# Gathering the split-precision matmuls of a linear-attention step into one stretch behind the inter-chunk term

## What was changed

In every attention step the projection, the values, and both feature products are put in one stretch, and this stretch stands behind the inter-chunk term and ahead of the masked values. Before, projection and the first feature product stood ahead of the inter-chunk term, the second feature product behind the masked values, and the values behind the output projection. The values product gets a wait for `yt_done` of the step before, since it shares its bank with the transposed `y`. The other engines' programs are not changed.

```diff
+                if attends and i > 0:
+                    pe.wait_ge(st_done, g * (NCHUNK - 1) + i)
+                    for h in range(HG):
+                        nc.tensor.matmul(OUT[:, h * EV:(h + 1) * EV], phi[:, u, 0, h, c * P:(c + 1) * P],
+                                         state[:, i % 2, h, :], start=(h == 0), stop=False, skip_group_check=True)
+
                 if i < 0:
                     if g == 0 and i == -PROJ_AHEAD:
                         pe.wait_ge(xlo_done, 1)
                     if g == 0 and i == -PROJ_AHEAD + 1:
                         pe.wait_ge(xlo_done, NU)
+                if ahead(g, i, PROJ_AHEAD, slots):
                     project()
-                    if ahead(g, i, FEAT_AHEAD, slots):
-                        values()
-                elif ahead(g, i, PROJ_AHEAD, slots):
-                    project()
+                if ahead(g, i, FEAT_AHEAD, slots):
+                    if i > 0:
+                        pe.wait_ge(yt_done, n)
+                    values()
 
                 if ahead(g, i, FEAT_AHEAD, slots):
                     if i == -FEAT_AHEAD:
                         pe.wait_ge(wf_split, 1)
                     feature(0)
-
-                if attends and i > 0:
-                    pe.wait_ge(st_done, g * (NCHUNK - 1) + i)
-                    for h in range(HG):
-                        nc.tensor.matmul(OUT[:, h * EV:(h + 1) * EV], phi[:, u, 0, h, c * P:(c + 1) * P],
-                                         state[:, i % 2, h, :], start=(h == 0), stop=False, skip_group_check=True)
+                    feature(1)
 
                 if attends:
                     pe.wait_ge(masked, n + 1)
...
                     last.then_inc(outp_ready, 1)
-
-                if ahead(g, i, FEAT_AHEAD, slots):
-                    feature(1)
 
                 if attends and i < NCHUNK - 1:
...
                 if attends and i > 0:
                     output(g, i - 1, STATE)
 
-                if i >= 0 and ahead(g, i, FEAT_AHEAD, slots):
-                    values()
                 if attends:
                     pe.wait_ge(y_done, n + 1)
```

## The computation

```python
def _favor_plus(x, W):
    sq = 0.5 * jnp.sum(x * x, axis=-1, keepdims=True)
    return jnp.exp(x @ W - sq) * INV_SQRT_NF

q, k, v = (heads(Wq), heads(Wk), heads(Wv))
qp = _favor_plus(q, W_feat)
kp = _favor_plus(k, W_feat)
# causal scan over tokens t:
#   S += k_t v_t^T;  z += k_t;  y_t = (q_t S) / (q_t z + EPS)
y = _causal_linear_attention(qp, kp, v)
return y.transpose(0, 2, 1, 3).reshape(Bb, Tt, H * HD) @ Wo
```

## The kernel as it stood

| what | value |
|---|---|
| time, median of 3 runs | 620.82 us (620.49 to 623.05) |
| profiled execution, span from first to last instruction | 621.1 us |
| mean granted TensorE clock in it | 0.990 |
| PE busy | 588.7 us, 95% of the span |
| ACT busy | 453.7 us, 73% |
| DVE busy | 337.3 us, 54% |
| POOL busy | 247.6 us, 40% |
| chain that ended last, by engine | PE 80%, DVE 8%, ACT 7% |

### Its profile

The page is one execution under the profiler, slowest core; times in us unless marked ns, Lnnn a source line. Parts: engine busy times, 40 slices in busy tenths (PEclk is TensorE's granted clock), DMA queues, the critical chain, the costliest instruction groups (busy, mean ns, idle before and its releaser), DMA issues.

```text
span 621.1 us, 12594 instructions
## 1 busy us (share of the span) xinstructions
PE 588.7 (95%) x4250; PEld 538.0 (87%) x4251; DVE 337.3 (54%) x848; ACT 453.7 (73%) x901; POOL 247.6 (40%) x231
## 2 busy tenths in 40 slices
PE   3999999999999999989999999799999999999996
PEld 2789899998878888869999999699999989898896
DVE  7856776554224555554455445344455445767754
ACT  4978778886526666668888888688888878877742
POOL 5246544667700000003433334233433335676654
PEclk9889999999999999999999999899999999999999
DMA  4107210002411122110000000000000000100102
GB/s 140 51 2 286 88 39 10 18 18 91 164 32 55 55 59 59 55 52 2 2 1 2 14 14 2 2 1 2 0 1 1 1 1 18 27 26 18 27 26 68
DMA packets 24587, 23.77 MB, mean 38 GB/s; under 512 B 3286, under 2 KB 20826, under 8 KB 24154
## 3 DMA queue, kind: packets, MB, share of 16 engines
q1 hardware_dynamic: 22490, 18.90, 9.6%
q0 software_dynamic: 2048, 4.20, 2.3%
HBM read 14.83 MB, written 8.26 MB: 37 GB/s over the span
## 4 chain that ended last, share of the span: by engine, by line
PE 80%; DVE 8%; ACT 7%; issue 2%; DMA 2%; POOL 1%; DVEq 0%; SPq 0%; ACTq 0%
PE bank L529 10%; PE bank L531 9%; PE bank L530 9%; PE bank L554 8%; PE bank L631 8%; PE bank L641 7%; PE bank L623 6%; PE bank L781 6%; PE bank L661 4%; PE bank L562 4%; PE bank L759 3%; PE bank L725 2%; DVE e_lo L1009 2%; ACT e_hi L855 2%; PE bank L653 2%
## 5 line engine op out<-in xcount | busy, mean ns | idle before, releaser
L446 POOL TENSOR_TENSOR e_lo<-e_b,e_hi 64x512 fp32r<-64x512 f32 x122 | 155.6, 1275 | 336.3 <-ACT e_hi L850 310.3
L1009 DVE TENSOR_TENSOR e_lo<-bank,e_hi 64x512 fp32r<-64x512 f32 x128 | 88.1, 688 | 28.4 <-ACT e_hi L855 27.3
L1023 DVE TENSOR_SCALAR den<-bank 128x4 f32<-128x4 f32 x64 | 10.4, 162 | 144.3 <-PE bank L631 144.3
L833 ACT ACTIVATE area<-bank 128x512 f32<-128x512 f32 x128 | 70.1, 596 | 7.1 <-PE bank L531 5.5
L554 PE MATMUL bank<-area 128*128 128x128 f32 x512 | 69.9, 280 | 4.9 <-issue 3.1
L631 PE MATMUL bank<-v,small 128*128 128x65 f32 x512 | 67.9, 276 | 4.1 <-DVE small L998 4.1
L855 ACT CAST e_hi<-bank 64x512 fp32r<-64x512 f32 x116 | 67.4, 581 | 2.1
L554 PEld LDWEIGHTS bank<-area 128*128 128x128 f32 x512 | 63.4, 195 | 5.6 <-issue 4.0
L631 PEld LDWEIGHTS bank<-v,small 128*128 128x128 f32 x512 | 62.5, 192 | 5.6 <-DVE small L998 5.1
L623 PEld LDWEIGHTS bank<-small,area 128*128 128x128 f32 x480 | 62.6, 191 | 5.1
L641 PEld LDWEIGHTS bank<-v,small 128*128 128x128 f32 x480 | 62.6, 191 | 4.9
(11 more groups left out here) (178 smaller groups left out, 1247.6 us busy)
## 6 DMA issues: line engine op xcount, KB each, us to landing
x_ring<-x_slots SPq DMA_DIRECT2D x39, 64.0 KB, 1.8
y_slots<-y_ring SPq DMA_DIRECT2D x39, 64.0 KB, 1.5
e_raw<-L_ffn_We SPq DMA_DIRECT2D x8, 256.0 KB, 3.8
x_slots<-be_bd SPq DMA_DIRECT2D x2, 1024.0 KB, 5.6
e_b<-L_ffn_be SPq DMA_DIRECT2D x1, 2048.0 KB, 9.2
x_sb<-L_attn_x SPq DMA_DIRECT2D x4, 256.0 KB, 4.4
out<-x_sb SPq DMA_DIRECT2D x3, 256.0 KB, 2.3
w_raw<-L_attn_Wq SPq DMA_DIRECT2D x4, 128.0 KB, 2.1
```

The lines of the kernel that those rows point to most:

```text
L446: return nc.gpsimd.tensor_tensor(stack_lo[rows, s, h, :], squares[rows, s, :], stack_hi[rows, s, h, :].bitcast(F32), ALU.subtract)
L833: nc.scalar.activation(phi[:, u, b // 2, b % 2 * 2 + h, :], FEAT[h][:, :], ACT.Exp).then_inc(phi_done, 1)
L1009: last = nc.vector.tensor_tensor(stack_lo[rows, s, h, :], proj_bank(i)[rows, :], stack_hi[rows, s, h, :].bitcast(F32), ALU.subtract)
```

## A guess before measuring

The prediction took TensorE's matmul stream, about 7.1 us a step, to bound the kernel before, and a loop through the state after. It summed 620.8 - 11 (fewer split-precision entries) + 28 (late state) = 638 us, 8 times in 10 between 622 and 646.

## On the chip

The edit cost 5.9% of the run time.

The changed kernel takes 658.38 us (median; 657.03 to 658.9) against 620.7 us before, a ratio of 1.059 (95% interval 1.0571 to 1.0609): it is slower by 37.7 us. The profiled execution has a span of 655.3 us, 34.2 us above that of before.

A forecast was written before the change was run, and what follows sets the result against it.

The forecast's parts named there:

- fewer entries into split precision: TensorE's attention steps: three longer first split matmuls (490 ns against 402) become one, saving some 0.18 us a step, 11 us.
- The term for the late state: Inter-chunk term on TensorE: a new wait for VectorE's state addition, 0.5 us a step over about 55 steps, 28 us.
- the one named: Across TensorE and VectorE: the loop state, values, division, subtractions, state was to set the attention step.
- TensorE sets the pace before: Attention steps before the change: TensorE busy all 60.00 us from 440 to 500 us, so a step lasts about 7.1 us.
- The state comes too late for the moved inter-chunk term: Inter-chunk term: state ready about 3.0 us after the masked values, wanted after about 2.5 us.
- The time that TensorE has from the first state matmul to the last key transpose: TensorE's gap before the moved inter-chunk term: 2.97 us, read with the projection standing in for the output matmuls.
- Nothing else waits: Attention steps: the sum held no term for any new wait except the inter-chunk term's for the state.
- The other side: Inter-chunk term: state there in time, only the 11 us left, about 610 us; faster by over 0.5% had chance 0.12.

## Afterwards

### Why the prediction was wrong

The direction was right and the size was not: 638 us was forecast, within 622 to 646, and it took 658.4 us. Two terms of the sum failed: the 11 us taken off for fewer entries into split precision, which measured nothing, and the scores' wait for the exponentials, which was put at nothing and measured 11.2 us in 12 steps. The term for the late state came out near its size, but by another loop than the one named.

**The main cause.** The change put the projection behind the inter-chunk term, which waits for the state of the step before; and VectorE adds that state only after it has subtracted the high part of this same projection. What had run ahead of the state thereby became part of the recurrence: inter-chunk term, projection, ScalarE's squares and casts, subtractions, state addition, in all 7.72 us a step where TensorE's own stream needs 7.12. With the inter-chunk term alone moved ahead of the projection, and nothing else gathered, the kernel took 657.2 us with the same step times. With the gathered stretch kept whole but put ahead of the inter-chunk term it took 626.3 us, with steps of 7.12 us. With VectorE's state addition put ahead of the subtractions, and TensorE's order as changed, it took 637.0 us, and the ordinary step was 7.12 us again. By the ratios to before (1.059 and 1.0236) this loop is worth about 22 us, and some 15 us are left. Of these, 10.1 us are waits of the scores for the exponentials in that last kernel, 11 times. The other 5 us or so are not placed by these runs; the kernel with the stretch ahead of the inter-chunk term, which has neither new wait, also kept 0.6% or 3.7 us.

Step by step:

- *TensorE sets the pace before, with a step of about 7.1 us.* Right: 7.12 us from score start to score start.
- *Two entries into split precision fewer save 0.18 us a step, 11 us.* Wrong. The first split matmul after fp32 work does show a longer row, but the fp32 products that then follow one another instead of following split ones take 0.17 us longer from start to start. The whole stream is 7.12 us either way, and the saving is nothing. What failed was to price a row by its duration; in a pipelined stream what counts is the distance between starts over the whole step.
- *The state comes too late for the moved inter-chunk term.* Right. The trace after shows the wait, 40 times and up to 1.0 us.
- *The loop runs through masked values, division, subtractions and state, with a wait of 0.5 us a step, 28 us in all.* Wrong branch. That loop is 7.33 us, as the kernel shows with ScalarE's high-part casts put ahead of the casts of the squares (645.2 us), and alone would cost 0.21 us a step. The one that sets the step is the parallel branch through ScalarE, whose chain from the projection to the last cast takes from 487.91 to 491.61, 3.7 us, and ends 0.3 us after `y`. I took the subtractions to follow `y`, though the trace of before already showed VectorE idle for ScalarE's cast, 0.45 us. So in an ordinary step the loop costs 0.60 us over before, where the forecast's net was 0.32 (0.5 less 0.18). It does so in three of four steps, as the step behind a wait for the exponentials has time to spare (7.23 us with and without the loop). That 28 us lay near the 22 measured is therefore partly luck. The time that TensorE has from the first state matmul to the last key transpose was also misread: the row taken, from the first step of a group, holds the values product in the place of the output matmuls, and not the projection. It is 2.97 us there and 3.11 us in an ordinary step of the changed kernel, so this misreading weighs little.
- *Nothing else waits.* Missed. The features' exponentials come behind ScalarE's squares and casts, and every fourth step the scores need them. From the start of the projection to the end of the exponentials it is 5.77 us in an ordinary step before and 5.79 after; but from the start of the projection to the next step's scores it is 5.87 us before and 4.99 after, since the projection now stands behind the inter-chunk term. So TensorE waits there too, with the rest gathered or not: with the inter-chunk term alone moved, this wait is 10.6 us in 11 steps. With the state addition first, these are the only longer steps in groups 1 and 2, 7.97 and 7.23 us against 7.12 and 7.17, and the kernel is still 2.4% slower than before. With the exponentials early as well, the wait is gone in the 15 steps of group 1 (107.5 us against 107.3 before), though the whole kernel gained nothing (637.6 us), as groups 0 and 3 lost elsewhere.

So the sum should have read 0 for the entries, about 22 us for the loop and 10 us or more for the exponentials, where I had -11, +28 and nothing; some 5 us stay open. The other side, about 610 us, isn't borne out either: its gain isn't there even where no wait for the state is left (626.3 us).

The Trainium skill, "Perfetto Trace Analysis", section "Optimization Strategies", says that when the matmul engine waits for other engines, those on the critical path are to be worked on. The runs agree and add that the order alone can be enough: exchanging two pairs of casts on ScalarE, which waits 82.5 us in all for the projection, took the inter-chunk term's wait from 23.5 to 8.1 us and the time from 658.4 to 645.2 us.

### What to carry to other kernels

Before moving work in the program of the engine that sets the pace, follow both ends of the moved work through the other engines' fixed orders: if its consumer stands ahead of the producer of something that it now waits behind, a pipeline has become a recurrence. Price such a loop by its longest branch, also those through an engine with much idle time, and look at the steps that wait for whole groups as well as at the ordinary step. Price a switch of precision by the starts over a whole period, not by the one row that looks longer.

### What the runs showed of the hardware

Going from fp32 to split-precision fp32r matmuls lengthens the first row (477.31 - 476.99 = 0.32 us to the next start, against 0.23 us in the middle of a stretch), but fp32 products that follow one another instead of split ones take as much more (masked values 0.89 against 0.86 us, state matmuls 0.90 against 0.83, output matmuls 0.49 against 0.42). One entry or three per step, a step without waits lasts 7.12 to 7.13 us. Why the fp32 products differ by what stands next to them isn't shown by these runs.

A VectorE subtraction of 128x256 numbers, with both inputs and the output outside PSUM, took 0.42 to 0.43 us, and 1.17 to 1.28 us in the eight cases in which GpSimd was subtracting as well, in the kernel with the state addition first and the exponentials early.
